# Shared-expert weights held raw on chip, routing cut into other pieces, expert weights loaded once per run, 143 blocks

## The diff under test

The shared expert's weights are loaded once, raw, into 24 KB per partition of SBUF after batch 1. In the last batch ScalarE copies their high parts and GpSimd subtracts their low parts; they are no longer split by halves in batches 0, 1, 12 and 13, nor written to DRAM and read back. The high part of the second batch's shared tokens is taken after the last batch and not within it. The routing's shared steps are placed at other points, its rank sums are made by halving additions in place of reductions, the count on TensorE goes into the middle of shared step 3, the one-hot tiles go in 7 sets from step 7 on (before: 8 from step 6), and the tables are made in more, smaller parts. In stage three the loads go by run (a stretch of blocks of one expert) and no more by block with a condition, a semaphore passes each landed run on, and there are 143 blocks.

```diff
@@ sync, last batch
-        sp.wait_ge(part_stored, 32 * shared_split)
-        sp.wait_ge(k_done, 2 * B)
-        shared.load_weight(sp, 0)
-        sp.wait_ge(v_done, ST * B)
-        shared.load_weight(sp, 1)
         back_stores(i - 1, i)
         shared.load_tokens(sp, 1)
-        sp.wait_ge(q_done, 2 * B)
-        shared.load_weight(sp, 2)
@@ gpsimd, a batch
             if back:
                 inverse_std(1, i - 1, var2, eps2, rstd2)
+            if not next1:
+                shared.weight_low(pool, 0)
+                shared.weight_low(pool, 1)
             output_low(i, 0)
+            if not next1:
+                shared.weight_low(pool, 2)
             output_low(i, 1)
...
-            for n in range(2, len(halves(i))):
-                expert_low(nth_half(i) + n)
@@ scalar, a batch
             if more:
                 context_high(n)
+            else:
+                act.wait_ge(k_done, 2 * B)
+                shared.weight_high(act, 0)
             square(i, 0)
...
             if more:
                 tokens_high(n, 1)
+            else:
+                act.wait_ge(v_done, ST * B)
+                shared.weight_high(act, 1)
             square(i, 1)
...
-            if not more:
-                act.wait_ge(v_done, ST * B)
-                shared.tokens_high(act, 1, 1)
             if back:
                 gate_parts_out(j)
...
@@ shared expert, new
+    def load_raw(queue):
+
+        flat = raw[:].rearrange("p w c d -> p (w c d)").rearrange("p (e k) -> p e k", e=SHARED_PARTS)
+        for e in range(SHARED_PARTS):
+            queue.dma_start(flat[:, e, :], T["w_experts"][HEADS + e]).then_inc(raw_loaded, 16)
+
+    def weight_high(act, which):
+        act.wait_ge(raw_loaded, 16 * SHARED_PARTS)
+        nc.scalar.copy(w[which][:, 0, :, :], raw[:, which, :, :]).then_inc(w_high, 1)
+
+    def weight_low(pool, which):
+        pool.wait_ge(w_high, which + 1)
+        nc.gpsimd.tensor_tensor(w[which][:, 1, :, :], raw[:, which, :, :], w[which][:, 0, :, :].bitcast(F32),
+                                ALU.subtract).then_inc(w_low, 1)
@@ routing
-    SETS = 8
-    FIRST_SET = 6
+    SETS = 7
+    FIRST_SET = 7
...
-            for part in range(2):
-                share(between.get(n + part, 0))
-                tiles = slice(part * NT // 2, (part + 1) * NT // 2)
-                link(v.tensor_reduce(out[:, tiles, :], work[:, tiles, :, :], AX_X, ALU.add))
+            share(between.get(n, 0))
+            width = n
+            while width > 2:
+                width //= 2
+                link(v.tensor_tensor(work[:, :, :, 0:width], work[:, :, :, 0:width], work[:, :, :, width:2 * width], ALU.add))
+            link(v.tensor_tensor(out, work[:, :, :, 0], work[:, :, :, 1], ALU.add))
...
         shared.tensor_step(pe, 2, 0)
-        shared.tensor_step(pe, 3, 1)
...
+        shared.up(pe, 3, 1, 0)
+        shared.down(pe, 2)
+        count_chosen()
+        shared.up(pe, 3, 1, 1)
@@ experts
+        def load_weights(r):
+
+            slot = r % WEIGHT_SLOTS
+            expert = sp.value_load(plan["runs"][0:1, 0, r:r + 1], min_val=0, max_val=HEADS - 1)
+            if r >= WEIGHT_SLOTS:
+                free_at = sp.value_load(plan["runs"][0:1, 1, r - WEIGHT_SLOTS + 1:r - WEIGHT_SLOTS + 2], min_val=1, max_val=RUN)
+                sp.wait_ge(down_ready, free_at)
...
+        def pass_on(r):
+
+            sp.wait_ge(weights_loaded[r % WEIGHT_SLOTS], 32 * (r // WEIGHT_SLOTS + 1))
+            sp.sem_inc(runs_loaded, 1)
...
-                pe.wait_ge(weights_loaded[turn % TURNS], 32 * nth)
                 pe.wait_ge(rows_ready, b + 1)
+                pe.wait_ge(runs_loaded, pe.value_load(table[0:1, 2, bass.ds(b, 1)], min_val=1, max_val=HEADS))
```

More of the change, by code:

```diff
@@ L128, in stage_attend @@
     parts_low = T["w_low"].bitcast(F32).rearrange("e p (h w) -> e h p w", h=2)
[L130 to L143, removed]
     assert B == HEADS
-    parts_split = 2 * JOBS
-    shared_split = nth_half(B - 3) + 3
+    parts_split = 2 * HEADS
     def pick(ap, i, *more):
@@ L200, in body @@
         def body(i, back=True, ahead2=True, more=True):
-            split = [(*half, nth_half(i) + n) for n, half in enumerate(halves(i))]
             if ahead2:
@@ L204, in body @@
                 load(ctx_in[:], pick(T["ctx_t"], i + 2), ctx_low, i + 2, ctx_loaded)
-            store_part(*split[0])
-            load_part(*split[1])
+            store_part(i, 0, 2 * i)
+            load_part(i, 1, 2 * i + 1)
             if back:
@@ L213, in body @@
                 sp.dma_start(mask[:], pick(T["mask_t"], i + 1)).then_inc(mask_loaded, 16)
[L214 to L217, removed]
+            store_part(i, 1, 2 * i + 1)
             if more:
-                load_part(i + 1, 0, split[-1][2] + 1)
+                load_part(i + 1, 0, 2 * (i + 1))
         body(0, back=False)
         body(1)
-        with sp.Fori(2, B - 4) as i:
+        shared.load_raw(sp)
+        with sp.Fori(2, B - 2) as i:
             body(i)
-        body(B - 4)
-        body(B - 3)
         body(B - 2, ahead2=False)
         i = B - 1
-        first_half, second_half = (i, 0), (i, 1)
         sp.wait_ge(ctx_low, B)
@@ L304, in _ @@
         body(1)
-        with pool.Fori(2, B - 4) as i:
+        with pool.Fori(2, B - 2) as i:
             body(i)
-        body(B - 4)
-        body(B - 3)
         body(B - 2, next2=False)
@@ L611, in body @@
                 queries_out(n, 1)
+            else:
+                shared.weight_high(act, 2)
             if back:
@@ L646, in _ @@
         body(1)
-        with act.Fori(2, B - 4) as i:
+        with act.Fori(2, B - 2) as i:
             body(i)
-        body(B - 4)
-        body(B - 3)
         body(B - 2)
         body(B - 1, more=False)
-        act.wait_ge(part_stored, 32 * parts_split)
         shared.hidden_high(act, 0, 0)
+        shared.tokens_high(act, 1, 1)
         shared.silu(act, 0, 1)
@@ L760, in body @@
             apply_mask(i, 3)
-            if not more:
-                shared.tokens_low(dve, 1)
             divide(i, 2)
@@ L802, in _ @@
         shared.hidden_low(dve, 0, 0)
+        shared.tokens_low(dve, 1)
         shared.hide(dve, 0, 1)
@@ L822, in shared_expert @@
     D, ST = C * P, S // P
-    assert count % 2 == 0 and SHARED_PARTS * T["w_high"].shape[2] == 3 * C * D
+    assert count % 2 == 0 and SHARED_PARTS * T["w_experts"].shape[2] == 3 * C * D
     def part(name):
@@ L838, in shared_expert @@
     base = T["base"].rearrange("b (t p) d -> b p t d", p=P)
[L839 to L851, removed]
+    raw = sb["shared_raw"]
+    raw_loaded, w_high, w_low = (part(n) for n in ("raw_loaded", "w_high", "w_low"))
+    def load_raw(queue):
[9 more added lines that the diff above has]
+                                ALU.subtract).then_inc(w_low, 1)
     def load_tokens(queue, n):
@@ L877, in up @@
             if isinstance(n, int) and n == 0 and half == 0:
-                weight_wait(pe, which)
+                pe.wait_ge(w_low, which + 1)
             if which == 0:
@@ L924, in hidden_high @@
         at_least(act, down_done, ST * n)
+        if isinstance(n, int) and n == 0:
+            act.wait_ge(w_low, 1)
         nc.scalar.copy(h_t[:, 0, 2 * half:2 * half + 2, :], silu_g[:, half, :, :]).then_inc(h_high, 1)
@@ L1001, in stage_route @@
     batches = shared.count
-    SETS = 8
-    FIRST_SET = 6
+    SETS = 7
+    FIRST_SET = 7
     group_ends = [PAIRS * (g + 1) // SETS for g in range(SETS)]
     RING = sb["lane_hot"].shape[1]
-    assert RING >= 2 * PAIRS // SETS and FIRST_SET + SETS < batches
+    assert RING >= 2 * -(-PAIRS // SETS) and FIRST_SET + SETS < batches
     scores, low, high, second, group, group_beats, group_rank, allowed, shut, open_scores, beats, rank, chosen, weight = (
@@ L1015, in stage_route @@
                         "block_hot", "token_high", "token_of", "spare"))
[L1016 to L1017 removed]
+    spare_row, spill, step_no, passed, nonempty, table_f, adds_before, number, run_i, number_of, order, runs_f, beyond = (
+        sb[n] for n in ("spare_row", "spill", "block_no", "passed", "nonempty", "table_f", "adds_before", "number", "run_i",
+                        "number_of", "order", "runs_f", "beyond"))
     same_expert = group_beats[:].rearrange("p t (a g) h -> p (t a g h)", a=1).rearrange("p (e t) -> p e t", e=E)
@@ L1037, in _ @@
             shared.transfers(sp, step)
-            if step == 12:
+            if step == 24:
                 sp.wait_ge(weight_ready, 1)
@@ L1082, in _, with count_chosen @@
     def _(pe):
+        def count_chosen():
+            flat = chosen[:].rearrange("p t e -> p (t e)")
+            pe.wait_ge(made, ROUTE_CONSTS)
+            pe.wait_ge(chosen_ready, 1)
+            nc.tensor.matmul(earlier_ps, earlier[:], flat, start=True, stop=True)
+            nc.tensor.matmul(counts_ps, all_ones[:], flat, start=True, stop=True).then_inc(counted, 1)
         shared.tensor_second(pe)
         shared.tensor_step(pe, 2, 0)
-        shared.tensor_step(pe, 3, 1)
```

(115 more changed lines are left out.)

107 lines of the change are left out of this document (58 added, 49 removed).

## The program it belongs to

```python
def sparse_norm(scores, nbias):
    t = relu(scores + nbias[0]); t = t * t
    return t / (t.sum(-1, keepdims=True) + 1e-32)

# attention: iQ = layernorm(x), iK = context
rq = (iQ @ Wq.T).reshape(b, q, H, 32)
kv = (iK @ Wkv.T).reshape(b, s, 2, H, 32)
scores = einsum('bqhd,bshd->bhqs', rq, kv[:, :, 0]) / sqrt(32)
scores = where(mask[:, None, :, :], -1e+32, scores)
o = einsum('bhqs,bshd->bqhd', sparse_norm(scores, nbias), kv[:, :, 1]).reshape(b, q, 512)
x = x + o @ Wo.T

# experts: h = layernorm(x), 4096 tokens
scores = sigmoid(h @ w_gate.T)                     # [T, 16], 4 groups of 4
# the two groups with the largest sum of their two best, then the 4 best experts in them
w = w / (w.sum(-1, keepdims=True) + 1e-06)
routed = einsum('tef,ehf,te->th', silu(h w1_e) * (h w3_e), w2_e, combine)
shared = silu(h @ w1_s.T) * (h @ w3_s.T) @ w2_s.T  # hidden width 512
x = x + routed + shared
```

## The kernel as it stood

| what | value |
|---|---|
| measured time, median of 3 | 1773.47 us |
| profiled execution, its own time / its span | 1776.8 / 1775.1 us |
| TensorE busy | 1638.6 us (92%) |
| VectorE / ScalarE / GpSimd busy | 1051.4 / 683.0 / 795.0 us |
| 680 to 720 us: TensorE busy, granted clock | 23.72 of 40 us, 0.70 |
| 760 to 800 us: TensorE, VectorE busy, clock | 33.39, 27.42 of 40 us, 0.91 |
| 800 to 840 us: TensorE, VectorE busy, clock | 34.35, 38.98 of 40 us, 0.91 |
| 880 to 920 us: TensorE, VectorE busy, clock | 40.00, 26.94 of 40 us, 1.00 |
| 960 to 1000 us: TensorE, VectorE busy, clock | 33.47, 30.77 of 40 us, 0.91 |
| 1100 to 1700 us: TensorE busy in each 100 us | 98.74 to 99.81 us, clock 1.00 |

### One profiled run, no edit

The page is one execution under the profiler, slowest core; times in us unless marked ns, Lnnn a source line. Parts: engine busy times, 40 slices in busy tenths (PEclk is TensorE's granted clock), DMA queues, the critical chain, the costliest instruction groups (busy, mean ns, idle before and its releaser), DMA issues.

```text
span 1775.1 us, 38216 instructions
## 1 busy us (share of the span) xinstructions
PE 1638.6 (92%) x11332; PEld 1333.7 (75%) x11333; DVE 1051.4 (59%) x1634; ACT 683.0 (38%) x1053; POOL 795.0 (45%) x756
## 2 busy tenths in 40 slices
PE   5888999999999885888999898999999999999996
PEld 5666777777777673877999776778888887778785
DVE  4777777777776875479666533444444444444443
ACT  4556666666666565211211112222222222222221
POOL 1443443444434442105662114555556555555553
PEclk9999999999999997989999999999999999999999
DMA  4565565555565657232222527777888777877774
GB/s 186 179 218 202 195 211 205 207 190 190 189 208 181 232 212 281 86 93 97 82 75 69 197 69 168 179 179 181 206 210 177 184 183 180 183 182 178 179 178 60
DMA packets 104418, 304.46 MB, mean 172 GB/s; under 512 B 14480, under 2 KB 16528, under 8 KB 103824
## 3 DMA queue, kind: packets, MB, share of 16 engines
q1 hardware_dynamic: 72080, 226.81, 36.4%
q0 software_dynamic: 32256, 76.70, 23.1%
HBM read 573.74 MB, written 129.24 MB: 396 GB/s over the span
## 4 chain that ended last, share of the span: by engine, by line
PE 60%; DVE 12%; issue 11%; POOL 7%; ACT 4%; DMA 3%; SPq 1%; POOLq 0%; ACTq 0%; DVEq 0%
PE banks L63 51%; PE banks L1398 3%; POOL expert_part_low L276 3%; DVE probs L726 3%; DVE rec L733 2%; PE banks L387 2%; PE banks L1422 2%; POOL rstd L266 2%; ACT probs L536 1%; DMA expert_part<-in_w_experts 1%; ACT expert_part_high L575 1%; POOL o_t L281 1%; DMA expert_weights<-weights_low 1%; PE banks L372 1%; ACT probs L544 1%
## 5 line engine op out<-in xcount | busy, mean ns | idle before, releaser
L63 PE MATMUL banks<-expert_weights,rows_t 128*128 x1728 | 470.1, 409 | 12.5 <-DMA expert_weights<-weights_low 6.0
L63 PEld LDWEIGHTS banks<-expert_weights,rows_t 128*128 128x128 f32 x1728 | 305.2, 190 | 70.4 <-issue 19.6
L1342 POOL DMA_INDIRECT out_rows<-result,row_of_place x144 | 229.3, 1593 | 215.8 <-DVE result L1525 134.2
L726 DVE TENSOR_TENSOR probs<-probs,bound 128x1024 f32<-128x1024 f32 x128 | 193.9, 1556 | 105.9 <-ACT probs L536 105.6
L63 PE MATMUL banks<-expert_weights,hidden_t 128*128 x864 | 223.3, 394 | 1.2 <-DVE hidden_t L1517 1.2
L1327 POOL DMA_INDIRECT rows<-xn_rows,token_of_place x144 | 151.7, 1053 | 136.5 <-DMA out_rows<-shared_base 49.2
L63 PE MATMUL banks<-shared_tokens_split,shared_w 128*128 128x256 f32 x1536 | 195.1, 289 | 9.3 <-DVE shared_tokens_split L944 9.3
L63 PEld LDWEIGHTS banks<-shared_tokens_split,shared_w 128*128 128x128 f32 x1536 | 192.5, 197 | 13.2 <-DVE shared_tokens_split L944 10.6
L63 PEld LDWEIGHTS banks<-expert_weights,hidden_t 128*128 128x128 f32 x864 | 158.8, 188 | 42.0 <-issue 2.2
L276 POOL TENSOR_TENSOR expert_part_low<-expert_part,expert_part_high 128x1536 fp32r<-128x1536 f32 x36 | 142.3, 3952 | 92.7 <-ACT expert_part_high L575 92.7
L1525 DVE TENSOR_SCALAR result<-banks,rows 128x512 f32<-128x512 f32 x144 | 108.1, 751 | 111.6 <-PE banks L63 111.6
(11 more groups left out here) (179 smaller groups left out, 2398.0 us busy)
## 6 DMA issues: line engine op xcount, KB each, us to landing
expert_weights<-weights_high SPq DMA_DIRECT2D x144, 1536.0 KB
expert_weights<-weights_low SPq DMA_DIRECT2D x144, 1536.0 KB
expert_part<-in_w_experts SPq DMA_DIRECT2D x36, 768.0 KB, 6.0
weights_high<-expert_part_high SPq DMA_DIRECT2D x36, 768.0 KB, 3.3
weights_low<-expert_part_low SPq DMA_DIRECT2D x36, 768.0 KB, 4.0
ctx_in<-in_ctx_t SPq DMA_DIRECT2D x16, 512.0 KB, 4.1
x_in<-in_x SPq DMA_DIRECT2D x16, 512.0 KB, 6.0
x_res<-in_x SPq DMA_DIRECT2D x16, 512.0 KB, 7.7
```

The lines of the kernel that those rows point to most:

```text
L63: instruction = nc.tensor.matmul(out, left, right, start=(first and n == 0 and k == 0), stop=(last and n == len(pairs) - 1 and k == 2))
L726: nc.vector.tensor_tensor(x, x, allowed, ALU.min).then_inc(masked, 1)
L1342: pool.indirect_dma_start(T["out"], bass.IndirectOffsetOnAxis(ap=plan["row"][:, b:b + 1], axis=0), result[:, b % 4, :], None, bounds_check ...
```

## Timing with the edit

The edit cost 1.6% of the run time.

The changed kernel took 1804.30 us (median of 4 runs) where the kernel before took 1773.76 us beside it: ratio 1.0158, 95% interval 1.0122 to 1.0195 (the medians alone differ by 1.7%). It is slower by 1.6%, and the interval lies wholly above 1; 1735 us, faster by 2.2%, had been forecast.

What follows compares the result with a forecast made beforehand. TensorE, busy 92% of the span, was taken to bound the kernel. Terms 12.7 + 2 - 4 + 3 + 13 + 3 + 6 + 4.8 - 2 = 38.5 us less gave 1735 us, range 1716 to 1757 us.

Steps and rivals of the forecast that it cites:

- the term of 2 us for a load that hides: Stage three: the additional register load per block on TensorE's sequencer should mostly hide; 2 us added.
- The rival that I named: Stage three: the register load before every block does not hide, 0.15 us each, 21 us; chance of slower 0.03.
- Four batches that no longer split an additional half of weights: Attention batches: the four that split an additional half lose it, 3 us off.
- The last batch: Last attention batch: read-back and ScalarE's wait go, 12.7 us off, 2 us for the clock, 4 us of new waits.
- Stage two: Stage two: TensorE's waits for VectorE shrink, 13 us of 20.1 us off, and 3 us for the clock.
- Stage three without the additional load: Stage three: the one wait for weights goes, 6.0 us, and one block less saves 4.8 us.

## Looking back

### Why the prediction was wrong

**The main cause.** The change put one more register load, of the block's run number, into TensorE's program between its transposes and the first product of every expert block, beside the slot number's load that already stood there. The forecast added 2 us for all 143 of them, since the load "should mostly hide". It cost 95 us: with that load and its wait moved to ScalarE, and all else of the change kept, the kernel took 1709.5 us in place of 1804.3; with one such load alone added to the kernel before, its value unused, that kernel went from 1771.4 to 1859.6 us. This is the step that failed, the term of 2 us for a load that hides, and it turned a gain of 3.4% into a loss of 1.6%.

**Why it did not hide.** The changed kernel's trace has the loads among the steps of TensorE's sequencer (PEldq). These are the additional load's, of the block whose first product starts at 1415.38 us (shortest, median and longest in ns, first and last start in us):

```profile
L1419 PEldq FUSED_REGOPS  x2: 46/98/151, 1414.4 to 1414.9; - x2
L1419 PEldq TENSOR_LOAD <-block_table x1: 304/304/304, 1414.5 to 1414.5; - x1
L1419 PEldq SEQ_ASSERT  x1: 18/18/18, 1415.1 to 1415.1; - x1
```

The slot number's load at the same head started at 1413.4 us, and its last step stood at 1414.2. The two follow one another, from 1413.4 to 1415.1 us, and the product comes right behind. The load instruction takes 0.301 us in the median of all 143; with the register steps around it that is some 0.7 us, an estimate from these rows, and in the runs an additional one costs (5.572 - 4.903) = 0.67 us per block. The Trainium skill, "DMA: Bandwidth & Descriptors", section "Latency and other measured facts", lists a floor of about 600 ns for a `tensor_load`. The trace does not agree for this instruction, whose 0.301 us is half of that; only with its register steps does it come near.

What TensorE has to do meanwhile shows where nothing waits, in the kernel with the load on ScalarE:

```profile
1518.15 1.55 PE L63 MATMUL banks<-expert_weights,hidden_t 128*128 x6
1519.54 0.60 PE L1410 MATMUL banks<-ident,rows 128*128 128x128 f32 x4
1519.90 1.64 PE L63 MATMUL banks<-expert_weights,rows_t 128*128 x6
```

From the start of one block's second product to the start of the next block's first product there are 1.75 us, six matmuls and four transposes; in the changed kernel it took 2.36 us (1413.02 to 1415.38). The runs fit a sequencer that finishes a load before it passes on what follows, while TensorE works on what was queued before. One load in that stretch costs little or nothing; two outlast the queued work. Not the number of loads in a block decides: three per block with two at the head took 1805.2 us, three with one at the head 1723.4 us. Nor does it help to put the load ahead of the wait for the rows (1806.0 us) or ahead of the transposes (1810.2 us), since both are the same stretch. A second load in the middle of a block costs less but not nothing: with seven of eight run numbers loaded there, a block took 5.02 us with one load in the middle and 5.37 us with two. Less work is queued there (1.61 us from one half of the first product to the other, 1409.93 to 1411.54), so the queued work alone does not say why the middle bears two loads better; that stays open.

**Why issue shows 68 us and the cost is 95.** In the rows the transposes last 0.60 us, but the products start 0.36 us behind the transposes' start when nothing waits: the modelled spans overlap by about 0.25 us. A gap first eats that overlap, which is booked nowhere, and only then appears as idle. 134 times some 0.25 us is 30 us or so, about the missing 27. The busy time says the same: over stage three TensorE is booked as busy for 728.25 us with the load and for 697.13 us with the load on ScalarE, with 3424 instructions in both. These 31.1 us and the 64.6 us of additional issue (66.2 against 1.6) make up the 95.

**The rival that I named was the right one, at a quarter of its price.** The strongest way to a slower kernel was said to be this load, at 0.15 us or 21 us in all, with a chance of 3% for slower. The load was seen and its price guessed at 0.15 us, where 0.67 was measured. The profile before already had 10 gaps of issue in stage three, 3.8 us, some at this very place, such as one of 0.35 us at 1405.43 us, a hint that one load already came near to what the queued work covers.

**The other terms, right in sign.** Ahead of stage three 29.7 us were forecast to go and 50.7 us went, but two of the terms were mis-sized by much, in opposite directions.

- Four batches that no longer split an additional half of weights: 3 us were forecast, 22.9 us came. Before, three of the intervals between the copies of the gate's parts lasted 46.1 to 47.7 us, where the others and those after the change lasted 40.4 (the copy at 155.44 us followed the one at 107.75 us, and after the change 145.25 followed 104.79); the stretch up to the first copy got 3.0 us shorter. The third half stood at the batch's end on ScalarE and GpSimd, and TensorE waited in the batch behind it:

```profile
133.90 0.66 PE L323 MATMUL banks<-ident,xn 128*128 128x128 f32 x4 [2.35 <-DVE x L698]
143.31 4.55 PE L63 MATMUL banks<-xn_t,wq 128*128 128x256 f32 x24 [3.75 <-DVE xn_t L690]
```

  These rows are of the kernel before. They could have been read ahead of the forecast; no run undid this part alone, so that the third half made these waits is argued and not shown.
- The last batch: 14.7 us were to go and 4 us to come, 0.2 us went. The wait of 12.7 us fell to 2.1, but the two new subtractions on GpSimd, 9.1 us, held VectorE's two normalisations for 9.28 us in place of 1.01, and TensorE waited 11.3 us for them. With the subtractions on VectorE the normalisations took 1.01 us and TensorE's wait for them 3.7 us. By the Trainium skill, "SBUF — State Buffer", section "Who interferes with whom", a VectorE instruction in a two-port mode and a GpSimd instruction take the shared pair for a whole instruction each, and the second is blocked until the first is done. The trace agrees that one stops the other, though no row names the mode: with the register load on ScalarE the pair of normalisations ended at 666.15 us, 0.28 us behind the pair of subtractions (665.87 us). I had counted the subtractions' length and not whom they stop.
- Stage two: 16 us were forecast, 27.5 us came. TensorE's waits for VectorE in it fell from 23.6 us (14.3 for the hidden values, 9.3 for the tokens) to 6.0 us (1.4, 1.5, and 3.1 for the chosen experts), and the granted clock of the stage rose from 0.96 to 1.00; TensorE's 1920 instructions were busy for 284.58 us before and 274.21 us after, so some 10.4 us of the gain go with the clock, where 3 had been put down; 17.6 and 10.4 us are the 28.0 us by which the two windows below differ. The views give, for the stretch, busy time of PE, PEld, DVE, ACT and POOL, then clock, DMA share and GB/s, first before, then after:

```profile
736.00:1046.00 310.00, 284.58 (x1920) 261.37 (x1920) 203.70 (x376) 54.08 (x81) 101.60 (x133) 0.96 0.30 97
```

```profile
713.00:995.00 282.00, 274.21 (x1920) 253.47 (x1920) 195.21 (x381) 54.15 (x81) 96.92 (x133) 1.00 0.33 107
```

- Stage three without the additional load: 10.8 us were forecast for the wait and the block; with the load on ScalarE the stage took 712.9 us in place of 728.9, so 16.0 us went. Issue gaps falling from 3.8 to 1.6 us are 2.2 of the missing 5.2 us; the remainder was not traced.

Without the load the whole change is worth 69 us of span (1775.1 to 1706.0), or 62 us by the medians (1771.4 to 1709.5); the forecast, without its 2 us for the load, said 40.5.

### What to carry to other kernels

Price every register load on the engine that fills the span, and look at what that engine has queued where the load stands: one load between two groups of matmuls cost little here, and a second one cost 0.67 us in every block, 95 us in all, where the wait for weights that the change was to save was 6.0 us. In this kernel a wait that depends on a table's value belonged on an engine with time to spare, one whose result the busy engine waits for anyway. Work moved to GpSimd must be placed by what VectorE does at that time, and not by GpSimd's own idle time.

### What the runs showed of the hardware that I had not expected

- Issue gaps in this trace understate a sequencer's cost: 68 us booked, 95 us paid.
- A register load that waits for nothing and feeds nothing stops TensorE about as much as one that is used: 88 us for 144 of them, against 95 us for 143.
- The load instruction takes 0.301 us in the median, and the register steps around it make some 0.7 us of it.
- Two VectorE instructions of 1.01 us together took 9.28 us beside two GpSimd subtractions of 9.14 us.
